# Source scores of two attention layers made from weights times vector, and a selection matrix built later

## The diff under test

The source scores a_s = (x W) att_src are computed as x (W att_src). VectorE multiplies the weights of a layer with the attention vector ahead of time (`scores`): for the first layer in the block before, for the second between the fourth and the fifth turn of the first layer's output loop. TensorE then makes the spread source scores from the transposed inputs, with that vector broadcast as the stationary operand, in one wide product (`asb`), after the last transpose and before the last two feature tiles. The diagonal matrix and the ones go. VectorE makes the logits of the first three target tiles, and ScalarE their exponentials, ahead of the last feature tile. GpSimd builds the selection matrix after the first layer's exponentials.

```diff
+            h_order[l].insert(h_order[l].index(("xT", 3 + l, TT - 1)) + 1, f"asb{l}")
...
+            sp.dma_start(AV[0], bcast128(a["as1"])).then_inc(av_in, 16)
...
-            for i, name in enumerate(("as1", "ad1", "gb1", "as2", "ad2", "gb2")):
+            for i, name in ((1, "ad1"), (2, "gb1"), (4, "ad2"), (5, "gb2")):
                 sp.dma_start(GB[i], bcast(a[name])).then_inc(gb_in, 16)
+            sp.dma_start(AV[1], bcast128(a["as2"])).then_inc(av_in, 16)
...
-            pool.wait_ge(feat, 4 * TT)
+            pool.wait_ge(exped, p_first[2] + TT)
             link(pool.memset(SELE, 1.0))
...
+                    if item == f"asb{l}":
+                        pe.wait_ge(gas_ok, l + 1)
+                        read_out(pe, G[("xT", 3 + l, TT - 1)])
+                        wide_rows(G[item], KC, lambda c: GAS[l][:, c:c + 1].to_broadcast([128, P]), lambda c: XT[:, c, :], P)
+                        continue
...
-                g = G[f"asb{l}"]
-                pe.wait_ge(diag_ok, TT * (l + 1))
-                claim(pe, g)
-                for t in range(TT):
-                    last = mm(buf(g)[0:P, 128 * t:128 * t + P], ONES, DG[:, t, :], start=True, stop=True)
-                last.then_inc(pe_done, 1)
...
+                    if t == TT:
+                        g = G[f"asb{l}"]
+                        evac(g, nodes(ASB), tiles(buf(g), P))
                     if 0 <= t - 2 < TT:
+                        if t - 2 == TT - 1:
+                            for i in range(3):
+                                edge_exp(l, i)
                         evac_h(l, t - 2)
-                g = G[f"asb{l}"]
-                evac(g, nodes(ASB), tiles(buf(g), P))
...
+            def scores(l):
+                dve.wait_ge(av_in, 16 * (l + 1))
+                dve.wait_ge(gw_in[l], 16)
+                for c in range(KC):
+                    last = dve.tensor_tensor_reduce(GJ, (G1, WA)[l][:, c, :], AV[l], 1.0, 0.0, ALU.mult, ALU.add, GAS[l][:, c:c + 1])
+                    if c < KC - 1:
+                        link(last)
+                last.then_inc(gas_ok, 1)
+
+            scores(0)
             add_down(2)
...
-                for t in range(TT):
+                def target_scores(t):
                     read_out(dve, G[(("h", l), t)])
-                    link(dve.tensor_tensor_reduce(HACC[:, 0, :], NODE[:, t, :], att_s, 1.0, 0.0, ALU.mult, ALU.add, AS[:, t:t + 1]))
-                    dve.tensor_scalar(DG[:, t, :], IDENT, AS[:, t:t + 1], None, ALU.mult).then_inc(diag_ok, 1)
-                    link(dve.tensor_tensor_reduce(HACC[:, 0, :], NODE[:, t, :], att_d, 1.0, 0.0, ALU.mult, ALU.add, AD[:, t:t + 1]))
+                    link(dve.tensor_tensor_reduce(GJ[0:P, :], NODE[:, t, :], att_d, 1.0, 0.0, ALU.mult, ALU.add, AD[:, t:t + 1]))
+
+                dve.wait_ge(feat, (4 + l) * TT)
+                for t in range(3):
+                    target_scores(t)
                 read_out(dve, G[f"asb{l}"])
...
                 for i in range(TT + 3):
+                    if 3 <= i < TT:
+                        target_scores(i)
                     if i < TT:
                         edge_logits(i)
+                    if l == 0 and i == TT - 1:
+                        scores(1)
                     if 0 <= i - 3 < TT:
                         node_out(i - 3)
```

More of the change, by code:

```diff
@@ L199, in emit @@
         GB = [at(31616 + D * i, D, P) for i in range(6)]
-        ASB = at(36224, N, P)
+        ASB = at(31616, N, P)
+        AV = [at(24704, D), at(31616 + 3 * D, D)]
+        GAS = [at(14558 + KC * i, KC) for i in range(2)]
+        GJ = at(44500, D)
         G1 = at3(36616, KC, D)
@@ L203, in emit @@
         PG = [at3(30133 + N * i, TT, P, P) for i in range(2)]
-        DG = at3(44500, TT, P, P)
         MB = at3(41224, TT, N, P)
@@ L242, in emit @@
         CMB = at(52731, TT, P)
-        AS = at(52736, TT, P)
         AD = at(52741, TT, P)
@@ L249, in emit @@
         BNR = at(52800, PH)
-        ONES = at(44360, P, P)
         SLD = nc.dram_tensor("slot_rows", (NT, 256), BF16, kind="Internal").ap()
@@ L293, in emit @@
         gw_in, gb_in = [sem("gw_in0"), sem("gw_in1")], sem("gb_in")
-        diag_ok = sem("diag_ok")
+        av_in, gas_ok = sem("av_in"), sem("gas_ok")
         w_in = [sem(f"w_in{i}") for i in range(4)]
@@ L336, in emit @@
         for l in range(2):
+            h_order[l].insert(h_order[l].index(("xT", 3 + l, TT - 1)) + 1, f"asb{l}")
+        for l in range(2):
             take_all(proj_order[l])
@@ L359, in emit @@
             take_all(h_order[l])
-            take(f"asb{l}", 1)
             take_weights(f"gt{l}", f"gv{l}")
@@ L559, in _, with bcast128 @@
                 sp.dma_start(BNV[:, v, :], a[name]).then_inc(bn_in, 16)
+            def bcast128(v):
+                return v.rearrange("(o n) -> o n", o=1).broadcast_to([128, v.shape[0]])
             sw = [a["s_w1T"], a["s_w3T"]]
@@ L1087, in apply_norm, with edge_exp @@
                                scale=RSTD[:, c:c + 1]).then_inc(feat, 1)
+            def edge_exp(l, i):
+                j, n = col(i)
+                act.wait_ge(negmax, p_first[2 + l] + i + 1)
+                act.activation(EB[i], EB[i], ACT.Exp, bias=NMX[:, j, n:n + 1], scale=-1.0, accum_out=DEN[:, j, n:n + 1]).then_inc(exped, 1)
             def evac_h(l, t):
@@ L1717, in _ @@
             dve.tensor_scalar(MB, CNT, 0.0, NEG, ALU.is_equal, ALU.mult).then_inc(mask_ok, 1)
-            link(dve.memset(ONES, 1.0))
+            def scores(l):
[7 more added lines that the diff above has]
+            scores(0)
             add_down(2)
@@ L1744, in _ @@
             for l in range(2):
-                dve.wait_ge(gb_in, 96)
-                att_s, att_d, bias = GB[3 * l:3 * l + 3]
+                dve.wait_ge(gb_in, 64)
+                att_d, bias = GB[3 * l + 1:3 * l + 3]
                 if l == 1:
```

## What the kernel has to compute

```python
def gat_conv(x, src, dst, W, att_src, att_dst, bias, num_nodes):
    h = x @ W
    a_s = h @ att_src
    a_d = h @ att_dst
    e = leaky_relu(a_s[src] + a_d[dst], 0.2)
    m = segment_max(e, dst, num_segments=num_nodes)
    e = exp(e - m[dst])
    denom = segment_sum(e, dst, num_segments=num_nodes)
    alpha = e / denom[dst]
    out = segment_sum(alpha[:, None] * h[src], dst, num_segments=num_nodes)
    return out + bias
```

## The kernel as it stood

| | us | share of the span |
|---|---|---|
| median of three runs | 1587.01 (1586.76 to 1593.95) | |
| profiled execution, its own time | 1586.08 | |
| its span | 1584.3 | 100% |
| TensorE matmuls busy | 1379.2 | 87% |
| TensorE weight loads busy (beside the matmuls) | 1053.1 | 66% |
| VectorE busy | 965.4 | 61% |
| ScalarE busy | 493.9 | 31% |
| GpSimd busy | 307.5 | 19% |
| mean granted TensorE clock, of full speed | 0.92 | |

### Its profile

How to read it: one execution, slowest core, us unless ns; L and a number is a source line. 1 busy time by engine, 2 the same in 40 slices (tenths; PEclk the granted TensorE clock), 3 DMA queues, 4 the chain that set the end, 5 groups by cost and what they waited for, 6 DMA issues and landing times.

```text
span 1584.3 us, 20135 instructions
## 1 busy us (share of the span) xinstructions
PE 1379.2 (87%) x6463; PEld 1053.1 (66%) x6463; DVE 965.4 (61%) x1478; ACT 493.9 (31%) x1046; POOL 307.5 (19%) x322
## 2 busy tenths in 40 slices
PE   7886999777789799984589999988799888999998
PEld 4555888637765588873356556555465578998887
DVE  6997999948853466652817888964633535443112
ACT  2104777408631244441221111103211234432110
POOL 2112666500112266550300000002500000000000
PEclk9897999858899899996889999998999869999999
DMA  9601111165220111244041100102100001223221
GB/s 334 212 0 63 44 44 53 35 174 127 65 70 0 40 50 43 34 96 92 0 123 40 40 1 1 60 0 92 50 0 0 1 17 54 71 74 97 78 79 51
DMA packets 69520, 99.20 MB, mean 63 GB/s; under 512 B 11475, under 2 KB 50745, under 8 KB 68802
## 3 DMA queue, kind: packets, MB, share of 16 engines
q1 hardware_dynamic: 62898, 97.44, 21.3%
q0 software_dynamic: 6528, 0.48, 0.4%
HBM read 81.39 MB, written 16.51 MB: 62 GB/s over the span
## 4 chain that ended last, share of the span: by engine, by line
PE 60%; DVE 13%; issue 5%; ACT 2%; DMA 1%; SPq 1%; POOL 0%; DVEq 0%; ACTq 0%; POOLq 0%
PE PS L811 10%; PE PS L740 7%; PE PS L750 7%; PE PS L775 6%; PE PS L1056 3%; PE PS L1057 3%; PE PS L1058 3%; PE PS L1030 2%; PE PS L1032 2%; PE PS L1031 2%; PE PS L875 2%; PE PS L957 2%; PE PS L923 2%; PE PS L902 2%; PE PS L757 2%
## 5 line engine op out<-in xcount | busy, mean ns | idle before, releaser
L740 PE MATMUL PS<-arena 128*125 128x384 f32 x720 | 241.6, 495 | 7.8 <-DMA arena<-in_W1s 5.4
L690 POOL DMA_INDIRECT logits<-arena x204 | 198.1, 971 | 159.3 <-DVE arena L1509 45.5
L740 PEld LDWEIGHTS PS<-arena 128*125 128x125 f32 x720 | 136.3, 192 | 103.0 <-issue 8.0
L1075 ACT ACTIVATE arena<-PS 125x625 f32<-125x625 f32 (+4 forms) x114 | 86.9, 764 | 284.0 <-PE PS L757 81.4
L811 PE MATMUL PS<-src_high,onehot_nodes 125*128 x408 | 114.8, 363 | 32.4 <-ACT onehot_nodes L1117 17.3
L750 PE MATMUL PS<-arena 128*128 128x500 f32 (+1 forms) x496 | 137.6, 435 | 1.1 <-issue 1.0
L1519 DVE SCALAR_TENSOR_TENSOR arena<-PS,arena 128x772 f32<-128x772 f32 x102 | 98.2, 962 | 65.7 <-PE PS L811 65.7
L750 PEld LDWEIGHTS PS<-arena 128*128 128x128 f32 (+1 forms) x496 | 78.1, 193 | 66.3 <-issue 62.5
L1792 DVE TENSOR_TENSOR w_low_part<-w_raw,w_high_part 128x768 fp32r<-128x768 f32 x48 | 46.0, 958 | 105.2 <-ACT w_high_part L1277 104.5
L811 PE MATMUL PS<-dst_high,onehot_nodes 125*128 x408 | 108.0, 346 | 0.0
L811 PE MATMUL PS<-dst_low,onehot_nodes 125*128 x408 | 107.1, 344 | 0.0
(11 more groups left out here) (309 smaller groups left out, 2605.9 us busy)
## 6 DMA issues: line engine op xcount, KB each, us to landing
arena<-slot_rows SPq DMA_DIRECT2D x34, 384.0 KB, 3.6
logits<-arena SPq DMA_DIRECT2D x1, 12208.0 KB, 50.2
arena<-logits SPq DMA_DIRECT2D x5, 2187.5 KB
w_raw<-in_W1c SPq DMA_DIRECT2D x24, 384.0 KB, 3.4
w_raw<-in_W SPq DMA_DIRECT2D x24, 384.0 KB, 3.0
arena<-in_G SPq DMA_DIRECT2D x2, 2304.0 KB, 9.1
logits<-arena POOLq DMA_INDIRECT x204
arena<-in_s_w2T SPq DMA_DIRECT2D x8, 384.0 KB, 8.2
```

What stands on the lines that cost most here:

```text
L690: pool.indirect_dma_start(out=LT[l], out_offset=bass.IndirectOffsetOnAxis(ap=TIX[:, j:j + 1], axis=0), in_=LGS[l][:, LH[l] * q:LH[l] * (q ...
L740: last = mm(buf(g)[0:P, 512 * s:512 * s + HALF], XT[:, c, t * P:(t + 1) * P], w[:, c, HALF * s:HALF * (s + 1)], start=c == 0, stop=c == KC ...
L1075: act.activation(dst, src, ACT.Copy).then_inc(copied[g % NPS], 1)
```

## A guess before measuring

TensorE was taken as the bound, idling for source scores in each attention layer. Gains of 10.7 us (first layer) and about 7 (second), less 7.5 for the collision with GpSimd, gave 10 us gained: 1577 us, range 1569 to 1583.

## Measured

Run time stayed within half a per cent, down by 0.32%.

The changed kernel took 1583.0 us (median of 20 runs, 1576.19 to 1585.75) against 1586.93 us for the kernel before (20 runs beside them): ratio 0.9968, 95% interval 0.9958 to 0.9978. The ratio is that of the two means, which differ by 5.1 us; the medians differ by 3.9. So it is 4 to 5 us faster. The profiled execution took 1582.97 us, its span is 1581.2 us.

What follows compares the result with a forecast made beforehand.

Steps and rivals of the forecast that it cites:

- TensorE's wait for source scores bounds the layers: Both attention layers: TensorE idles between last feature tiles and weighted rows, 14.6 us in the first, 11.3 in the second.
- logits and exponentials hide under two feature tiles: Behind the wide product in each layer: they overlap the last two feature tiles, leaving 1.7 us to the weighted rows.
- The wide product costs 3.3 us a layer: On TensorE before the last two feature tiles: six pairs of matmuls at 0.55 us, 3.3 us.
- The first layer gains 10.7 us before the collision, the second 7: Gap before weighted rows: 14.6 - 4.2 - 1.7 + 2.0 in the first layer, 11.3 - 4.2 - 1.7 + 1.4 in the second.
- The wait for the last transposed tile, 0.9 us: In each layer, beside the wide product's cost: about 0.9 us until the last transposed tile is copied out.
- The first layer's six products cost nothing: The first layer's six products of weights and vector fall into idle VectorE time.
- The second six collide with GpSimd, taking 11 to 16 us, and TensorE loses 7.5 us: Between two first-layer outputs: products alternate with selection-matrix operations, PSUM frees late, TensorE stalls 4 to 10 us; 7.5 us deducted.
- Slower, by a stall of 20 us: Slow case: every second-layer product, and the outputs behind them, wait for whole GpSimd operations; stall reaches 20 us, time 1589 us.

## Afterwards

### Why the gain was half of the forecast

The main cause of the small gain is that the two parts of the change collide. With the new source scores and the selection matrix left early, the two attention layers took 179.54 us instead of 190.19 (10.65 gained, ratio 0.9929); with only the selection matrix moved late they took 186.77 (3.42 gained, ratio 0.9977). Both together took 185.61, a gain of 4.58 (ratio 0.9968). The late selection matrix on GpSimd, a constant for the next block, meets the second layer's six products of weights and vector, which the new scores put on VectorE between two outputs of the first layer; the second output is read late, and TensorE, which needs its PSUM buffer (one of three that its outputs take in turn), waits. Moving those products to an idle stretch of VectorE, nothing else, gave the same 6.1 us back (179.55 us, ratio 0.9935).

This collision was forecast, and at more than it cost. What the forecast lacked is the price of the wide product, 6.58 us in each layer instead of 3.3: that is why the gain came out at half of it.

The prediction was 1577 us with a range of 1569 to 1583, the measured time 1583.0, at the range's upper edge, and within 0.5% of the time before, to which 0.35 was given (0.62 to more than 0.5% faster). The direction and the mechanisms held; the gain in the layers was 4.6 us, and 10.2 was forecast.

- *TensorE's wait for source scores bounds the layers, and logits and exponentials hide under two feature tiles.* Right. The gap between the last features and the weighted rows (the attention weights times the features, TensorE's last groups of a layer) fell from 14.6 to 1.5 us (1.7 forecast) in the first layer and from 11.3 to 1.5 in the second. The first weighted group ran in 6.7 us at a granted clock of 1.00 instead of 8.42 at 0.78 and 7.88 at 0.83. That is 1.7 and 1.2 us back, where 2.0 and 1.4 were forecast from a group of 6.45.
- *The wide product costs 3.3 us a layer.* This is the step that failed: it took 6.58 us. The price was read from a group of 496 records with 137.6 us busy as if two records were one pair of matmuls. In this trace each fp32 matmul leaves two records: a feature tile is 12 matmuls in the source and 24 records in the trace. So the group held 124 pairs, not 248, of 1.11 us each, and six pairs make 6.7 us. With only half of the product summed, the weighted rows followed 3.17 us sooner in each layer, so this cost is on the path. "True FP32: 4 passes through PE array" is what the Trainium skill says (FP8 and Floating Point Precision, TensorE Precision Notes). The trace agrees: 12 matmuls of 384 columns in 7.74 us are 1.68 ns a column, four cycles at 2.4 GHz.
- *The first layer gains 10.7 us before the collision, the second 7.* With the selection matrix left early, so without the collision, they gained 7.2 and 3.4, each short by the 3.3 us of the product and 0.2 to 0.3 more.
- *The wait for the last transposed tile, 0.9 us.* It was 1.0.
- *The first layer's six products cost nothing.* In the trace they stand at 1058.88 to 1064.85, each 0.96 us, while TensorE runs a 10.49 us group of the block before; VectorE still idles 4.68 us before the next reading of that group. Right.
- *The second six collide with GpSimd, taking 11 to 16 us, and TensorE loses 7.5 us.* Right in kind. They took 10.8 us (1158.64 to 1169.44), since only two of them met an affine select. TensorE lost 6.1 us: the next transposes started 3.0 us late (2.88 idle), they took 1.18 us until the weighted rows instead of 0.54, and the two groups behind took 15.47 us instead of 13.07. After the idle stretch the granted clock was 0.50 for 6 us.
- *Slower, by a stall of 20 us.* It didn't come: the three products beside GpSimd's memset took their usual 0.96 us, and the scaling of the output out of PSUM its usual 1.02 us beside an affine select.

Against the 10.2 us forecast, the product took 6.6 more and the stall 1.4 less, which with small terms of 0.4 leaves the 4.6 measured. That the time is still on the edge of the range is partly luck: with the stall as large as forecast it would have lain outside.

The Trainium skill (SBUF — State Buffer, Who interferes with whom) says that a VectorE instruction with two SBUF inputs contends with a GpSimd instruction that reads SBUF, not with one that only writes it, and that the port pair they share is an exclusive lock. The trace agrees on both: the product took 0.96 us beside the memset, and beside an affine select 3.37 us, of which only the last 0.8 us lie behind that select's end.

What stays open is why the times moved by somewhat more than the two layers did in the run with half of the wide product (about 10 us against 6.3).

### What to carry to other kernels

Before a row's count is turned into a price per matmul, count the same line in the trace for a piece of work whose matmuls are known: fp32 matmuls showed as two records here, and taking two records for two matmuls halved a price (3.3 for 6.58 us). When two moves each look good, look for what the second puts where the first just made the engine busy: here one line of waiting decided whether the change gained 5 or 11 us. A job that nothing waits for, such as a constant matrix on GpSimd, belongs beside VectorE work that has slack (here early in the layer, where the logits that it delayed still ended 5.7 us before the weighted rows that need them), not beside two-input SBUF operations ahead of one that frees a PSUM buffer.

### What the runs showed of the hardware

- Alternating with affine selects, a VectorE product of 0.96 us and a GpSimd operation of 2.74 us took 3.37 and 3.35 us each: each ended only 0.8 and 2.6 us after the other engine's running instruction had ended, so it waits for what is left of that one. A VectorE `tensor_scalar` of 0.56 us took up to 3.06 us beside them (in the kernel before with a late selection matrix).
- While GpSimd ran its memset, neither it nor the products were slowed: the memset took 2.65 us with products beside it and 2.66 without, and the products 0.96 us.
- An idle stretch of 2.88 us cost TensorE about as much again afterwards, at a granted clock of 0.50: 3.0 us in the changed kernel, where this lasted 6 us, and 1.8 in the run with half of the wide product, where the same idle stretch came and the clock was back at 1.00 after little more than 3.
- The same kernel's single times lay between 1576.19 us at a mean granted clock of 0.932 and 1585.75 us at 0.923: the spread of runs is twice the change's whole effect. A stretch that runs at a clock of 1.00 throughout repeats far better (85.65, 85.65 and 85.66 us for the same second layer in three kernels); the start of the first layer, where TensorE idles and the clock is 0.50 for a while, took 36.2 us in three kernels and 37.5 in a fourth.
